# The last stage of a transformer kernel moved into the block of its experts, with 71 expert steps in place of 72

**Profiler page.** The page is one execution under the profiler, slowest core; times in us unless marked ns, Lnnn a source line. Parts: engine busy times, 40 slices in busy tenths (PEclk is TensorE's granted clock), DMA queues, the critical chain, the costliest instruction groups (busy, mean ns, idle before and its releaser), DMA issues. The chain is left out here.

```text
span 1940.8 us, 27858 instructions
## 1 busy us (share of the span) xinstructions
PE 1611.5 (83%) x8676; PEld 1116.5 (58%) x8677; DVE 865.4 (45%) x2069; ACT 815.4 (42%) x1767; POOL 372.6 (19%) x346
## 2 busy tenths in 40 slices
PE   5778888988987988997997988728999999999900
PEld 4656554554554554554553433217999999999900
DVE  4124375466566566566676677340111101101158
ACT  1343436545455545555555446402333333333302
POOL 1012111101301301301302120241222122122234
PEclk8989999998998998998997879858999999999955
DMA  6102322122222222212121321185666666666453
GB/s 169 44 22 76 81 74 68 50 75 70 68 72 78 63 72 78 64 61 56 53 77 55 98 80 46 35 294 166 182 177 186 185 173 186 189 173 183 114 173 97
DMA packets 113997, 206.93 MB, mean 107 GB/s; under 512 B 17232, under 2 KB 65616, under 8 KB 113904
## 3 DMA queue, kind: packets, MB, share of 16 engines
q1 hardware_dynamic: 97440, 176.69, 29.0%
q0 software_dynamic: 16464, 29.08, 7.3%
HBM read 154.59 MB, written 50.59 MB: 106 GB/s over the span
## 5 line engine op out<-in xcount | busy, mean ns | idle before, releaser
L794 DVE TENSOR_REDUCE mx<-ps 128x1 f32<-128x512 f32 x512 | 329.2, 684 | 224.6 <-PE ps L482 221.9
L661 ACT ACTIVATE probs<-ps 128x512 f32<-128x512 f32 x512 | 277.7, 596 | 202.1 <-PE ps L490 195.0
L1144 PEld LDWEIGHTS ps<-xTe,w 128*128 128x128 f32 x2304 | 270.8, 193 | 5.4 <-issue 1.8
L1144 PE MATMUL ps<-xTe,w 128*128 128x128 f32 x2304 | 271.5, 276 | 1.2 <-ACT xTe L1168 1.2
L1154 PE MATMUL ps<-w,heT 128*128 x1152 | 260.5, 379 | 0.0
L1197 DVE TENSOR_TENSOR ye<-ps,b 128x256 f32<-128x256 f32 x72 | 30.6, 425 | 480.5 <-PE ps L1154 480.5
L1154 PEld LDWEIGHTS ps<-w,heT 128*128 128x128 f32 x1152 | 213.3, 190 | 26.2
L490 PE MATMUL ps<-qst,kst 64*128 64x512 f32 x512 | 169.3, 532 | 40.5 <-ACT probs L661 40.5
L482 PE MATMUL ps<-kst,qst 64*128 64x512 f32 x512 | 160.4, 459 | 45.9 <-DVE mx L794 42.8
L1216 POOL DMA_INDIRECT x_all<-ye,xrow x72 | 112.2, 1559 | 434.7 <-DVE ye L1200 419.5
L490 PEld LDWEIGHTS ps<-qst,kst 64*128 64x128 f32 x512 | 64.1, 195 | 218.3 <-issue 122.8
(11 more groups left out here) (217 smaller groups left out, 2008.6 us busy)
## 6 DMA issues: line engine op xcount, KB each, us to landing
w<-in_L_ffn_W_dram SPq DMA_DIRECT2D x72, 1024.0 KB, 5.6
xin<-in_x_dram SPq DMA_DIRECT2D x32, 512.0 KB, 3.5
qst<-qk_parts SPq DMA_DIRECT2D x192, 64.0 KB
kst<-qk_parts SPq DMA_DIRECT2D x192, 64.0 KB
xrow<-xs SPq DMA_DIRECT2D x72, 136.0 KB
qk_parts<-qkhi SPq DMA_DIRECT2D x32, 256.0 KB, 2.1
qk_parts<-qklo SPq DMA_DIRECT2D x32, 256.0 KB, 2.2
w<-in_L_ffn_W_dram POOLq DMA_DIRECT2D x8, 1024.0 KB, 13.7
```

The source lines that it names most:

```text
L661: fn(probs[:, n // 4 % 2, n % 4, :], full(act, key), ACT.Exp, scale=HD ** -0.5).then_inc(drain_sem(key), 1)
L794: v.tensor_reduce(mx[:, g % 2, qt, head:head + 1], full(dve, key), AX_X, ALU.max).then_inc(drain_sem(key), 1)
L1144: ins = mm(pH[j][:, f, :], w1[:, r % WRING, kc, f * P:(f + 1) * P], xTe[j][:, kc, :], start=kc == 0, stop=kc == KC - 1)
```

**Timings so far.**

| what | us |
|---|---|
| device time, median of 3 runs | 1943.02 |
| device time of the profiled execution | 1942.62 |
| span of the profiled execution | 1940.8 |
| last stage, first load issued to the end of the span | 1854.42 to 1940.8 |
| VectorE busy from 1870 to 1875, of 5.00 | 4.90 |
| L1312, addition of eps, 128x4, in six of the batches | 1.59 to 1.67 |
| L1312 otherwise | 0.17 |
| L1325, four subtractions with gain, first batch | 3.83 |
| L1325, other batches | 1.66 |
| 512 KB load (xin), issue to landing, median | 3.5 |
| issue of the loads of g2 and be2 | 0.50 and 0.42 |

**Reference program.**

```python
comb = jnp.sum(jax.nn.one_hot(topk_i, E, dtype=x.dtype) * topk_p[..., None], axis=-2)
h = jax.nn.gelu(jnp.einsum('bsd,edf->bsef', x1, W1) + b1, approximate=False)
y = jnp.einsum('bsef,efd->bsed', h, W2) + b2
moe_out = jnp.einsum('bse,bsed->bsd', comb, y)
return _layernorm(x1 + moe_out, g2, be2)
...
h = _layernorm(h + _L1_ffn_ref(h, ...), axis=-1)
```

**Change tried.** The number of steps falls from 72 to 71. The third block is gone: what it did stands behind the expert loop of each engine, in the second block. The loads of h3, g2 and be2 are issued during the first expert steps, GpSimd adds be2 to h3 between its last scatter-adds (`n` from 67 to 70, two batches each), each batch has an `x1b` buffer and small tiles of its own, and the results are written in place of `x1b`.

```diff
-STEPS = B * T * 2 // P + E
+STEPS = B * T * 2 // P + E - 1
...
@@ sync
+                if isinstance(n, int) and 1 <= n <= B // 2:
+                    c = n - 1
+                    pair = h3_all[2 * c * T:2 * (c + 1) * T].rearrange("(t p) d -> p t d", p=P)
+                    sp.dma_start(h3b[c][:], pair).then_inc(h3b_loaded[c], 16)
+
+            sp.dma_start(g2t[:], bcast(a["L1_ffn_g2"], D)).then_inc(gains_loaded, 16)
+            sp.dma_start(be2t[:], bcast(a["L1_ffn_be2"], D)).then_inc(gains_loaded, 16)
             pipeline(sp, 0, body)
+            sp.wait_ge(y_added, 16 * STEPS)
+            for b in range(B):
+                sp.dma_start(x1b[b][:], by_batch(x1_all, b)).then_inc(x1b_loaded[b], 16)
+            for b in range(B):
+                sp.wait_ge(out_ready, b + 1)
+                sp.dma_start(out[b].rearrange("(t p) d -> p t d", p=P), x1b[b][:]).then_inc(out_stored, 16)
+            sp.wait_ge(out_stored, 16 * B)
...
@@ scalar
             pipeline(act, 0, body)
+            for b in range(B):
+                j = b
+                act.wait_ge(shift2_ready, b + 1)
+                for t in range(TT):
+                    ins = fn(x1b[b][:, t, :], x1b[b][:, t, :], ACT.Identity, scale=rstd2[j][:, 1, t:t + 1], bias=shift2[j][:, t:t + 1])
+                ins.then_inc(out_ready, 1)
...
@@ vector
+            dve.wait_ge(gains_loaded, 32)
+            for q in range(B + 2):
+                if q < B:
+                    dve.wait_ge(x1b_loaded[q], 16)
+                    moments(q, 0, x1b[q])
+                if 1 <= q <= B:
+                    b, j = q - 1, q - 1
+                    for t in range(TT):
+                        ins = v.scalar_tensor_tensor(out=x1b[b][:, t, :], in0=x1b[b][:, t, :], scalar=mv2[j][:, 0, t, 0:1], in1=g2t[:],
+                                                     op0=ALU.subtract, op1=ALU.mult)
+                    link(ins)
+                    dve.wait_ge(rstd2_ready[0], b + 1)
+                    dve.wait_ge(h3_biased, b + 1)
...
@@ gpsimd
+                if isinstance(n, int) and n > (LOOPS + 1) * RING:
+                    for b in range(2 * (n - (LOOPS + 1) * RING - 1), min(B, 2 * (n - (LOOPS + 1) * RING))):
+                        pool.wait_ge(h3b_loaded[b // 2], 16)
+                        q.tensor_tensor(h3_of(b), h3_of(b), be2t[:].unsqueeze(1).to_broadcast([P, TT, D]), ALU.add
+                                        ).then_inc(h3_biased, 1)
+
+            q.memset(half2[:], -0.5).then_inc(half2_ready, 1)
+            pool.wait_ge(gains_loaded, 32)
             pipeline(pool, 1, body)
-            pool.wait_ge(y_added, 16 * STEPS)
-
-        blk.close()
-        p2.close()
...
-            load(0)
-            sp.dma_start(g2t[:], bcast(a["L1_ffn_g2"], D)).then_inc(gains_loaded, 16)
-            sp.dma_start(be2t[:], bcast(a["L1_ffn_be2"], D)).then_inc(gains_loaded, 16)
-            for q in range(QUADS):
-                if q % 2 == 0:
-                    pair = h3_all[q * T:(q + 2) * T].rearrange("(t p) d -> p t d", p=P)
-                    sp.dma_start(h3b[q // 2][:], pair).then_inc(h3b_loaded[q // 2], 16)
-                if 1 <= q + 1 < NB:
-                    load(q + 1)
```

More of the change, by code:

```diff
@@ L1063, in tower @@
         NJ = range(2)
+        LOOPS = (STEPS - 1) // RING - 1
         p2 = ctx.enter_context(ExitStack())
@@ L1084, in pipeline @@
                 body(n, n, 0)
-            with eng.Fori(0, STEPS // RING - 2) as it:
+            with eng.Fori(0, LOOPS) as it:
                 for r in range(RING):
                     body(it * RING + RING + r, r, it + 1)
-            for n in range(STEPS - RING, STEPS + lag):
+            for n in range((LOOPS + 1) * RING, STEPS + lag):
                 body(n, n % RING, n // RING)
@@ L1097, in ring_value, with h3_of @@
             return m * 32 + 16 * (r // WRING + 1)
+        g2t = sbuf(p2, "g2t", [P, D])
+        be2t = sbuf(p2, "be2t", [P, D])
+        half2 = sbuf(p2, "half2", [P, TT])
+        h3b = [sbuf(p2, f"h3b{c}", [P, 2 * TT, D]) for c in range(B // 2)]
+        x1b = [sbuf(p2, f"x1b{b}", [P, TT, D]) for b in range(B)]
+        stats2 = [sbuf(p2, f"stats2_{b}", [P, 2, TT, 6]) for b in range(B)]
+        mv2 = [sbuf(p2, f"mv2_{b}", [P, 2, TT, 2]) for b in range(B)]
+        ve2 = [sbuf(p2, f"ve2_{b}", [P, 2, TT]) for b in range(B)]
+        rstd2 = [sbuf(p2, f"rstd2_{b}", [P, 2, TT]) for b in range(B)]
+        shift2 = [sbuf(p2, f"shift2_{b}", [P, TT]) for b in range(B)]
+        gains_loaded, half2_ready, h3b_loaded = sem("gains_loaded"), sem("half2_ready"), sems("h3b_loaded", B // 2)
+        h3_biased, x1b_loaded = sem("h3_biased"), sems("x1b_loaded", B)
+        var2, rstd2_ready, shift2_ready = sems("var2_ready"), sems("rstd2_ready"), sem("shift2_ready")
+        out_ready, out_stored, own2 = sem("out_ready"), sem("out_stored"), sem("dve_own2")
         blk = ctx.enter_context(ExitStack())
         block2 = blk.enter_context(nc.Block())
+        def h3_of(b):
+            return h3b[b // 2][:, b % 2 * TT:(b % 2 + 1) * TT, :]
         pX = ps[:, 0, 0:KC * P]
@@ L1203, in _, with link, moments @@
             pipeline(dve, 1, body)
+            own = Count(own2)
+            def link(ins):
+                own.link(dve, ins)
+            def moments(j, n, src):
+                for t in range(TT):
+                    ins = v.bn_stats(stats2[j][:, n, t, :], src[:, t, :])
+                link(ins)
+                for t in range(TT):
+                    ins = v.bn_aggr(mv2[j][:, n, t, :], stats2[j][:, n, t, :])
+                link(ins)
+                v.tensor_scalar(ve2[j][:, n], mv2[j][:, n, :, 1], EPS, None, ALU.add).then_inc(var2[n], 1)
+            dve.wait_ge(gains_loaded, 32)
[5 more added lines that the diff above has]
+                    b, j = q - 1, q - 1
+                    for t in range(TT):
+                        ins = v.scalar_tensor_tensor(out=x1b[b][:, t, :], in0=x1b[b][:, t, :], scalar=mv2[j][:, 0, t, 0:1], in1=g2t[:],
+                                                     op0=ALU.subtract, op1=ALU.mult)
+                    link(ins)
+                    dve.wait_ge(rstd2_ready[0], b + 1)
+                    dve.wait_ge(h3_biased, b + 1)
+                    for t in range(TT):
+                        ins = v.scalar_tensor_tensor(out=x1b[b][:, t, :], in0=x1b[b][:, t, :], scalar=rstd2[j][:, 0, t:t + 1],
+                                                     in1=h3_of(b)[:, t, :], op0=ALU.mult, op1=ALU.add)
+                    link(ins)
+                    moments(j, 1, x1b[b])
+                if q >= 2:
+                    b, j = q - 2, q - 2
+                    dve.wait_ge(rstd2_ready[1], b + 1)
+                    v.scalar_tensor_tensor(out=shift2[j][:], in0=mv2[j][:, 1, :, 0], scalar=-1.0, in1=rstd2[j][:, 1],
+                                           op0=ALU.mult, op1=ALU.mult).then_inc(shift2_ready, 1)
         @block2.gpsimd
@@ L1217, in body @@
                                          ye[1 - j][:], None, compute_op=ALU.add).then_inc(y_added, 16)
-            pipeline(pool, 1, body)
-            pool.wait_ge(y_added, 16 * STEPS)
-        blk.close()
-        p2.close()
[L1226 to L1258, removed]
-            load(0)
-            sp.dma_start(g2t[:], bcast(a["L1_ffn_g2"], D)).then_inc(gains_loaded, 16)
-            sp.dma_start(be2t[:], bcast(a["L1_ffn_be2"], D)).then_inc(gains_loaded, 16)
-            for q in range(QUADS):
-                if q % 2 == 0:
-                    pair = h3_all[q * T:(q + 2) * T].rearrange("(t p) d -> p t d", p=P)
-                    sp.dma_start(h3b[q // 2][:], pair).then_inc(h3b_loaded[q // 2], 16)
-                if 1 <= q + 1 < NB:
-                    load(q + 1)
[L1269 to L1349, removed]
-                ins.then_inc(out_ready, 1)
+                if isinstance(n, int) and n > (LOOPS + 1) * RING:
[3 more added lines that the diff above has]
+                                        ).then_inc(h3_biased, 1)
@@ new lines, in _, with rsqrt @@
+            q.memset(half2[:], -0.5).then_inc(half2_ready, 1)
+            pool.wait_ge(gains_loaded, 32)
+            pipeline(pool, 1, body)
+            pool.wait_ge(half2_ready, 1)
+            def rsqrt(b, n):
+                pool.wait_ge(var2[n], b + 1)
+                q.tensor_tensor(rstd2[b][:, n], ve2[b][:, n], half2[:], ALU.pow).then_inc(rstd2_ready[n], 1)
+            for b in range(B + 1):
+                if b < B:
+                    rsqrt(b, 0)
+                if b >= 1:
+                    rsqrt(b - 1, 1)
```

**Effect.** The kernel now needs 1.1% less time.

The changed kernel takes 1919.74 us (median of four runs, 1916.65 to 1929.69) against 1942.44 us for the kernel before, measured beside it: 22.7 us less, a ratio of 0.989 with a 95% interval from 0.9857 to 0.9922. The profiled execution is the one of 1929.69 us, with a span of 1927.9 us. It is 10 to 13 us longer than the other three, and its trace shows that 9.30 us of its time were lost in the first block, which the change does not touch; so the two traces are laid side by side from the last matmul of that block (L639).

The account below looks back on a forecast made before the run. TensorE was taken to bound the expert steps and VectorE the last stage. Savings of 26.8 us, less 2.0 and 1.0 us given back, net 24 us: 1919 us, in a range of 1914 to 1927.

Parts of the forecast that it names:

- One step: Expert steps, set by TensorE: one step fewer takes 7.24 us off.
- The additions in the last stage: Last stage: GpSimd's be2 additions hold VectorE up; six eps additions are 8.6 us, the first subtraction 2.2 us more.
- The second batch's wait: Last stage: the second x1b came behind h3b, costing 3.93 us of idling; eight loads in a row remove it.
- The seam: Last scatter-add to last stage: vectors in place and no block to open let VectorE start near 1855, 4.9 us earlier.
- The give-back at the last scatter-add: End of expert steps: the last two be2 additions stand between the last two scatter-adds, giving back 2.0 us.
- The vectors ahead of the first rows: Start of expert steps: the vectors' loads are issued ahead of the first xrow, giving back 1.0 us.
- The loads of h3: First expert steps: h3b loads, 1 MB a step for four steps, should fit beside the weights.
- The way to a slower kernel: First expert steps: additional loads starve them, TensorE's clock is halved, costing 29 us or more: about 1948 us; slower 0.03.

**Why the prediction was right, and which terms were off.**

The forecast was 1919 us in a range of 1914 to 1927; the changed kernel takes 1919.74 us, 22.7 us less than before. The main cause is that GpSimd's additions of be2 to h3 no longer run beside VectorE in the last stage, where VectorE sets the pace: the chain of its work there went from 74.75 to 59.94 us, and 10.2 of these 14.8 us are the additions'. With those additions alone put back in the last stage, all else as changed, the chain took 70.12 us and the kernel 1925.61 us. The remaining causes, by size, are the missing expert step (7.2 us), a shorter way from the last scatter-add to the last stage (5.3 us), and the loads of x1b that come in a row and without a load of h3 between them (3.9 us). In the traces, from the end of the first block on, the gain is 22.2 us, where the forecast had 23.8; that the forecast time lies within a microsecond of the measured median is in part chance, as the four runs behind that median span 13 us.

- **One step, 7.24 us.** With 71 steps alone the kernel before ran 7.23 us shorter from the end of its first block on (1934.4 us in all). Right.
- **The additions in the last stage, 8.6 and 2.2 us.** The reading was that the addition of eps (1.59 us beside GpSimd's addition, 0.17 us else) and the first subtraction (3.83 instead of 1.66 us) wait for GpSimd. Both waits are gone after the change, and in the kernel with the additions put back seven waits of the addition of eps came back with 10.2 us in all. Right, as a mechanism and nearly in size; the first subtraction did not wait there (1.66 us), as the addition of eps ahead of it already had, so its own 2.2 us are read from the trace before:

```profile
1864.38 2.34 POOL L1291 TENSOR_TENSOR h3b<-h3b,be2t 128x1024 f32<-128x1024 f32 x1 [9.84 <-DMA h3b<-h_all]
...
1867.69 3.83 DVE L1325 SCALAR_TENSOR_TENSOR ob<-x1b,mv,g2t 128x256 f32<-128x256 f32 x4
1867.72 2.33 POOL L1291 TENSOR_TENSOR h3b<-h3b,be2t 128x1024 f32<-128x1024 f32 x1
```

VectorE's statistics, which read one tile, ran at their 1.41 us beside GpSimd's addition (1865.76 to 1867.17 in the kernel before, the addition until 1866.72). The Trainium skill, in "SBUF — State Buffer", section "Who interferes with whom", says that a VectorE instruction with two SBUF inputs, or one in a 2-port mode such as `tensor_scalar` can enter, contends with GpSimd (the one with two inputs only where GpSimd's instruction reads SBUF), and that one with a single input outside those modes does not. On these three the traces agree: the `tensor_scalar` and the subtraction with two tiles wait, the statistics do not. They do not show it for GpSimd's reciprocal roots, which read two small SBUF tiles: one ran from 1896.31 to 1897.49 in the kernel before, beside four subtractions (from 1896.14) that took 1.66 us, no more than the 1.67 us of the four instructions of the same kind and shape behind them with nothing of GpSimd beside them.
- **The second batch's wait, 3.93 us.** It is gone. Together with the two waits above the sum was 14.7 us for VectorE's chain; measured were 14.81.
- **The seam, 4.9 us.** From the issue of the last scatter-add to VectorE's start there were 12.90 us before and 7.64 after: 5.3 us less. The step was right and a little small. Of it, 3.9 us lie between the scatter-add and the first load, and 1.4 between that load and VectorE. Two small misses cancel in it: the load went out 3.64 us after the scatter-add was issued, where the forecast had 4.4, and VectorE began 4.00 us after the load, where it had 3.5. In the three other kernels without the third block the way took 7.68 to 7.87 us, in the one that keeps it, with 71 steps, 13.17. No kernel was run that had the vectors early and the block kept, so what the block's opening and what the vectors cost there is read from the waits, not shown by an experiment.
- **The give-back at the last scatter-add, 2.0 us: too small.** Measured were 3.3 us (6.08 instead of 2.76 us behind TensorE's last matmul). This is the term that was mis-sized. The forecast had GpSimd's own order in it, two additions ahead of the scatter-add, but left out that VectorE's last weighting waits for the same additions. It took 4.49 us instead of 0.35, ended only with the second addition, and the scatter-add that waits for it went out 0.87 us later, so 1.0 us behind the additions' end. The rest, 0.3 us, is that the two additions took 5.20 us there and not twice 2.34, less 0.2 us by which they began sooner. With the additions one step earlier the scatter-add went out 2.4 us sooner, and the kernel took 1915.29 us.
- **The vectors ahead of the first rows, 1.0 us: right, but not all that was lost there.** From the opening of the block to the first load of rows it took 1.69 us with the vectors' loads ahead and 0.83 us with them moved to the sixth step: 0.86 us. But the start of the experts cost 1.9 us in the trace after (5.37 us came off where the step is worth 7.24). The first rows were turned 1.47 us later after the first block's last matmul than before (32.38 instead of 30.91 us), 0.6 us of which is not the vectors', and the first step's matmuls took 0.40 us more (6.65 instead of 6.25), at a granted clock of 0.55 instead of 0.59. Both scatter between the kernels: those matmuls took from 5.66 to 6.65 us in the six traces, and the opening of the block came 13.07 to 13.61 us after GpSimd's last scatter of the first block in the four without the third block. The forecast put nothing down for that; what decides it stays open.
- **The loads of h3, no cost.** From the second step's matmuls to the end of TensorE's last there were 518.03 us before (1326.11 to 1844.14) and 510.79 after (1337.28 to 1848.07), 7.24 less, which is the one step; so the h3 loads, issued in that stretch and shortly ahead of it, held nothing up in it. Right.
- **The way to a slower kernel,** first steps starved of weights and more steps at half the clock, did not come. The half clock there is real, but ended with the first step: the windows have the clock at 0.59 from 1316 to 1326 us before and at 0.55 from 1326 to 1337 us after, so mostly at the lower level of 1.2 GHz, and the matmuls by W1 of the next step took 3.81 us, as they did before.

The two places where more was lost than forecast, 1.3 us at the last scatter-add and 0.9 us at the start of the experts, and the seam, which was 0.4 us better, explain why the traces give 22.2 us and the forecast 23.8.

**What to carry to other kernels.**

Look in a stage that VectorE sets for one of its small instructions that takes many times its usual time and ends with an instruction of GpSimd: GpSimd's work there is not free, though its own engine is idle half the time. When such work is moved, look where it lands: here the two between the last two scatter-adds cost 3.3 of the 10.2 us that moving the additions had given. And compare traces from a mark behind the part that did not change: the spans alone showed 12.9 us, from the mark it was 22.2.

**What the runs showed that was not expected.**

VectorE's wait was not over with the first of two GpSimd additions that followed each other. In the changed kernel its last weighting, a `tensor_scalar`, was issued 0.87 us after the first of them had begun (1848.79, 1847.92) and ended at 1853.28, 0.16 us after the second had ended. The records of the two additions overlap (1847.92 to 1850.83 and 1850.21 to 1853.12), so the trace shows no gap between them. VectorE's `tensor_tensor` just before, with one input in PSUM and one in SBUF, took its usual 0.42 us (at 1848.22) beside the same addition. The kernel with the vectors loaded later shows it again: its weighting began at 1835.88, 0.89 us after the first of two additions, took 4.47 us and ended at 1840.35, the additions at 1840.19. The Trainium skill, in the same section of "SBUF — State Buffer", says that whoever issues first holds the shared ports for its whole instruction and that the other is fully blocked; here the wait lasted through two instructions.

The first block, which is the same code in the changed kernel and in three of the others, ended at 1296.18 us in one execution and at 1284.93 to 1286.69 us in the others, with a granted clock of 0.70 against 0.80 from 1200 to 1250 us. Against the trace before it was 4.08 us late already at 1218 us, and 5.2 us more were lost from there to the end of the block. The 9.3 us are two fifths of the whole gain measured here. Why the clock was lower in that execution stays open.
